# SyncE's issue list reordered around the accumulator's store and reload

**Profile.** One profiled execution on the slowest core, in us unless ns is written; L12 is line 12 of the kernel. 1 busy time (PEld: TensorE's weight loads), 2 busy tenths in 40 slices (PEclk: granted clock), 3 DMA queues, 4 the chain that ended last, 5 costly groups with the idle time before them and its releaser, 6 DMA issues.

```text
span 2679.7 us, 64693 instructions
## 1 busy us (share of the span) xinstructions
PE 2379.3 (89%) x15361; PEld 2113.0 (79%) x15361; DVE 1902.8 (71%) x5856; ACT 1132.2 (42%) x2707; POOL 1853.3 (69%) x2078
## 2 busy tenths in 40 slices
PE   2789999999779999999887999999978999999998
PEld 1678888888768888888676888888867888988883
DVE  7677777677666777777665777677766787777766
ACT  3344444444434444444443444444444444444435
POOL 6567777678557777777574877677755788777770
PEclk7899999999989999999998999999999999999999
DMA  8867767667666667777765676666766666666663
GB/s 259 258 194 202 208 199 204 201 196 219 207 195 185 203 199 203 203 206 206 236 182 175 197 210 205 198 198 198 220 211 199 194 198 197 201 194 192 200 172 114
DMA packets 735236, 538.43 MB, mean 201 GB/s; under 512 B 90800, under 2 KB 650304, under 8 KB 734912
## 3 DMA queue, kind: packets, MB, share of 16 engines
q1 hardware_dynamic: 537600, 330.21, 41.8%
q0 software_dynamic: 49696, 134.83, 17.5%
q10 hardware_dynamic: 147680, 70.84, 9.3%
HBM read 492.53 MB, written 47.19 MB: 201 GB/s over the span
## 4 chain that ended last, share of the span: by engine, by line
SPq 47%; issue 19%; PE 12%; DMA 10%; DVE 7%; ACTq 2%; ACT 2%; POOL 1%; DVEq 0%; POOLq 0%
SPq L290 37%; DMA accd<-ACC 8%; SPq L286 6%; PE pF L1112 4%; PE pO L1202 3%; PE pS L1112 2%; ACTq L290 1%; DVE PB L839 1%; SPq L335 1%; SPq L277 1%; PE pPT L1183 1%; DVE QU L873 1%; DMA STAGE<-in_wo 1%; SPq L328 1%; PE pO L1203 1%
## 5 line engine op out<-in xcount | busy, mean ns | idle before, releaser
L533 POOL DMA_INDIRECT VV<-in_vc,IDXC x1024 | 1043.9, 1019 | 411.4 <-issue 347.3
L652 ACT ACTIVATE PB<-PB,BIAS 128x544 f32<-128x544 f32 x512 | 384.3, 751 | 813.8 <-DVE BIAS L839 805.5
L1202 PEld LDWEIGHTS pO<-PTS,VV 128*128 128x128 f32 x4096 | 543.0, 198 | 195.5 <-DVE OTL L822 163.6
L1202 PE MATMUL pO<-PTS,VV 128*128 128x128 f32 x4096 | 573.6, 285 | 136.1 <-DVE OTL L822 134.6
L839 DVE CUSTOM_DVE_ANT_0 PB<-pS,MASK 128x544 f32<-128x544 f32 x512 | 369.4, 722 | 324.6 <-PE pS L1112 316.8
L1112 PE MATMUL pS<-KK,QTH 128*128 128x288 f32 (+1 forms) x2048 | 470.1, 319 | 48.3 <-DMA KK<-kd 35.3
L1112 PE MATMUL pF<-WH,XH 128*128 128x512 f32 x768 | 319.9, 416 | 65.4 <-DVE WL L822 40.9
L1112 PEld LDWEIGHTS pS<-KK,QTH 128*128 128x128 f32 x2048 | 333.0, 197 | 55.4 <-issue 55.1
L1183 PE MATMUL pPT<-IDENT,PB 128*128 128x128 f32 x2048 | 317.4, 279 | 4.1 <-DVE PB L854 2.1
L554 POOL TENSOR_TENSOR RSTD<-RV,EXPO 128x4 f32<-128x4 f32 (+1 forms) x192 | 187.9, 979 | 190.9 <-DVE RV L877 189.2
L1112 PE MATMUL pF<-WH,XL 128*128 128x512 f32 x768 | 316.5, 412 | 0.0
(11 more groups left out here) (104 smaller groups left out, 3975.7 us busy)
## 6 DMA issues: line engine op xcount, KB each, us to landing
KK<-kd SPq DMA_DIRECT2D x3088, 64.0 KB
KK<-kd ACTq DMA_DIRECT2D x1008, 64.0 KB
VV<-in_vc,IDXC POOLq DMA_INDIRECT x1024
ACC<-accd SPq DMA_DIRECT2D x64, 256.0 KB, 2.8
accd<-ACC SPq DMA_DIRECT2D x64, 256.0 KB
XR<-in_xT SPq DMA_DIRECT2D x63, 256.0 KB
TAB<-tabd SPq DMA_DIRECT2D x63, 256.0 KB
kd<-KOUT SPq DMA_DIRECT2D x26, 512.0 KB
```

The costliest lines, as they stand in the source:

```text
L533: nc.gpsimd.indirect_dma_start(out=VV[:, b, blk, :], out_offset=None, in_=vc, in_offset=bass.IndirectOffsetOnAxis(ap=IDXC[:, par, n:n + 1] ...
L652: nc.scalar.activation(PB[:, u % 2, :], PB[:, u % 2, :], ACT.Exp, bias=BIAS[:, u:u + 1], scale=-1.0, accum_out=RSUM[:, u:u + 1]).then_inc( ...
L1202: mm(pO[:, 0:P], VV[:, b, k, hk * D:(hk + 1) * D], PTS[:, u % 2, k, :], start=(k == 0), stop=False)
```

**Starting point.**

| | before |
| --- | --- |
| median of 3 runs | 2676.39 us (2675.63 to 2681.27) |
| the profiled execution, its own time | 2681.93 us |
| its span in the profile | 2679.7 us |
| granted TensorE clock, mean | 0.955 |
| busy: PE, DVE, POOL, ACT | 89%, 71%, 69%, 42% |
| chain that ended last, by engine | SPq 47%, issue 19%, PE 12%, DMA 10%, DVE 7% |
| chain that ended last, by line | SPq L290 37%, DMA accd<-ACC 8%, SPq L286 6%, PE pF L1112 4% |
| DMA, mean of the span | 201 GB/s |

**Computes.**

```python
def attention(x, Wq, Wk, Wv, Wo, q_norm_w, k_norm_w, k_cache, v_cache, block_table, cache_seqlens):
    q, k = rope(rmsnorm(x @ Wq.T, q_norm_w), pos), rope(rmsnorm(x @ Wk.T, k_norm_w), pos)
    v = x @ Wv.T
    k_all = concat([k_cache[block_table], k])        # 512 cached + 32 new keys a sequence
    v_all = concat([v_cache[block_table], v])
    scores = einsum('bqhd,bkhd->bhqk', q, k_all) * SCALE      # 4 query heads share a key head
    probs = softmax(where(valid, scores, -1e30))
    return einsum('bhqk,bkhd->bqhd', probs, v_all).reshape(B, S, HQ * D) @ Wo.T

def second(x, session_ids, channel_counts, seq_lens, W_sess, b_sess, W2, b2):
    h = gelu(einsum('bct,bch->bht', x * cmask, W_sess[session_ids]) + b_sess[session_ids])
    return (einsum('bht,hs->bst', h, W2) + b2) * tmask

x = x + attention(x, ...)
x = x + second(x, ...)
```

**Modification.** The wait for a landed store becomes a function of its own, `acc_kept`, and stands with the reload `acc_in` behind key batch 0 of the next tile. Key batch 3 is issued in two halves: the first ahead of the loads of `TAB` and `XR`, the second behind them. The store comes ahead of the load into `KIN` or the store of `KOUT`. At the start and the end of a pass, weight pieces stand between halves of key batches.

```diff
--- before.py
+++ after.py
@@ -340,6 +340,8 @@
                 sp.dma_start(accd[bass.ds(p + 1, 1), bass.ds(t, 1)].rearrange("a b p n -> p (a b n)"), ACC[:, :])\
                     .then_inc(d_out, 16)
 
+            def acc_kept(T):
+
                 sp.wait_ge(d_out, (T + 1) * 16)
 
                 sp.sem_inc(s_step, 1)
@@ -405,27 +407,43 @@
                 load_k(sp, p, t, b, lo, hi)
 
             def tile(p, T, t, par, ahead, nxt, c):
+                def more_wo(n):
+
+                    sp.wait_ge(v_wol, p * QH + 2 * n)
+                    load_wo(p, n)
+
                 if ahead == 0 and nxt:
 
                     sp.wait_ge(t_qt, T * 3 + 3)
 
                     sp.sem_inc(s_step, 1)
+                    for k in (2, 3):
+                        load_w(sp, p + 1, k)
+                keys(p, T, t, 3, 0, NPP // 2)
                 if ahead or nxt:
 
                     sp.wait_ge(g_rope, T * 3 + 3)
                     load_tab(t + 1 if ahead else 0)
-                    if ahead == 0:
-                        for k in (2, 3):
-                            load_w(sp, p + 1, k)
-                        sp.wait_ge(v_wl, pieces(p + 1, 0))
-                        load_w(sp, p + 1, 4)
                     if ahead >= 2 or nxt:
 
                         sp.wait_ge(v_xl, T + 2)
                         load_x(sp, t + 2 if ahead >= 2 else 1 - ahead)
+                if ahead == 0 and nxt:
+                    sp.wait_ge(v_wl, pieces(p + 1, 0))
+                    load_w(sp, p + 1, 4)
+                if known(t) == 1:
+                    more_wo(1)
+                keys(p, T, t, 3, NPP // 2, NPP)
                 if ahead == 1 and nxt:
                     load_w(sp, p + 1, 0)
-                keys(p, T, t, 3)
+                if ahead == 0 and nxt:
+                    sp.wait_ge(v_wl, pieces(p + 1, 1))
+                    load_w(sp, p + 1, 5)
+                if known(T) == 1:
+
+                    sp.wait_ge(d_x0, 16)
+                elif known(T) != 0:
+                    acc_out(*((p - 1, T - 2, t + NT - 2) if known(t) in (0, 1) else (p, T - 2, t - 2)))
                 if c is not None and par == 0:
 
 
@@ -438,39 +456,24 @@
 
                     sp.wait_ge(v_kl, c - (AHEAD - 1))
                     store_k(sp, c, KOUT[:, :, :, :, :])
-                if known(T) == 1:
-
-                    sp.wait_ge(d_x0, 16)
-                elif known(T) != 0:
-                    if known(t) in (0, 1):
-                        acc_out(p - 1, T - 2, t + NT - 2)
-                    else:
-                        acc_out(p, T - 2, t - 2)
+                if ahead == 0 and nxt:
+
+
+                    sp.wait_ge(d_kd, (p * CHUNKS + 2 * CHUNKS) * 16)
+                p1, t1 = (p, t + 1) if ahead else (p + 1, 0)
+                if ahead or nxt:
+                    keys(p1, T + 1, t1, 0, 0, NPP // 2)
+                    if known(t) == 1:
+                        more_wo(2)
+                    keys(p1, T + 1, t1, 0, NPP // 2, NPP)
                 if known(T) != 0:
+                    if known(T) != 1:
+                        acc_kept(T - 2)
                     if known(t) == 0:
                         acc_in(p - 1, NT - 1)
                     else:
                         acc_in(p, t - 1)
-
-                def more_wo(n):
-
-                    sp.wait_ge(v_wol, p * QH + 2 * n)
-                    load_wo(p, n)
-
-                if known(t) == 1:
-                    more_wo(1)
-                if ahead == 0 and nxt:
-                    sp.wait_ge(v_wl, pieces(p + 1, 1))
-                    load_w(sp, p + 1, 5)
-
-
-                    sp.wait_ge(d_kd, (p * CHUNKS + 2 * CHUNKS) * 16)
                 if ahead or nxt:
-                    p1, t1 = (p, t + 1) if ahead else (p + 1, 0)
-                    keys(p1, T + 1, t1, 0, 0, NPP // 2)
-                    if known(t) == 1:
-                        more_wo(2)
-                    keys(p1, T + 1, t1, 0, NPP // 2, NPP)
                     if known(t) == 1:
                         more_wo(3)
                     if ahead == 0:
@@ -490,10 +493,12 @@
                     for k in range(4):
                         l1_tile(k, k)
                     acc_out(p, T - 1, t - 1)
+                    acc_kept(T - 1)
                     acc_in(p, t)
 
             def after(T):
                 acc_out(NP - 1, T - 1, NT - 1)
+                acc_kept(T - 1)
 
             pairs(sp, tile, after)
```

**After the run.** The edit saved 5.4% of the run time.

The changed kernel takes 2533.25 us (median of 4 runs, 2532.45 to 2535.67) against 2678.83 us before, measured beside it (median of 4, 2675.63 to 2681.61): a ratio of 0.9463, with a 95% interval from 0.9444 to 0.9482, or 146 us less. The profiled execution's span is 2530.6 us, the mean granted clock 0.974.

The account below looks back on a forecast made before the run. SyncE's issue list bounds the kernel before, TensorE after: 2236 us for 64 tiles, about 165 for start and final layer and 120 for weight changes give about 2520, plus 20 for hiccups: 2540 us, between 2475 and 2620.

Parts of the forecast that it names:

- SyncE sets the pace and the landing wait lengthens its list: Attention tiles: SyncE's queue holds 47% of the span's chain; its wait for the store to land is 223.9 us in 64 waits.
- the wait is worth 3.5 us a tile: Between accumulator store and reload: 16 key loads of about 9 us put there make the 3.5 us wait vanish.
- TensorE then takes over at 34.9 us a tile: Attention part: about 238 matmuls a tile at TensorE's undisturbed pace, hence 34.9 us a tile, 2236 us for 64 tiles.
- The window that gave the 34.9 us: Profile stretch of the kernel before in which TensorE, undisturbed, ran 504 matmuls in 74 us, against 455 in an ordinary stretch.
- The prediction's 36.5 us a tile before: SyncE's time between two accumulator stores in the kernel before, forecast to fall by about 2.5 to 3 us.
- SyncE's list would take about 33.5 us a tile: SyncE's issue list from store to store after the change, within about 1.5 us a tile of TensorE's pace.
- the split of key batch 3 costs SyncE about 1 us a tile: One more start of a key batch, sized by the 1.0 us between the reload's issue and the next key load.
- the weight changes stay about as they were: Three weight changes, each some 40 us short of TensorE's pace, add 120 us; earlier weight pieces may give back a little.
- The strongest way to the other side: Reload about 5 us later delays the next projection: 1.5 us a tile, about 2770 us; slower overall had chance 0.07.
- the assumed pace: TensorE's undisturbed pace in the attention tiles, 34.9 us a tile, applied to all 64 tiles.
- 20 us had been set aside: Allowance over the whole run for hiccups in SyncE or TensorE reaching the other, added to about 2520 us.
- the sum: Whole kernel: attention tiles 2236 us, start and final layer about 165 us, weight changes 120 us; about 2520 us.

**Why the prediction was right, and where it was off.**

The main cause of the 146 us is the wait for the accumulator's store in SyncE's list: 223.9 us in 64 waits before, 6.4 us after. With the wait and the reload alone moved behind key batch 0, and no other part of the change, the kernel took 2550.81 us, 129 us less. The other 17 us need the rest of the reordering, mainly at the start (288.0 to 277.6 us) and at the weight changes (726.2 to 714.7 us).

- That SyncE sets the pace and the landing wait lengthens its list: right. Its share of the chain of waits fell from 47% to 4% and TensorE's rose from 12% to 45%. Another explanation, that the load into `KIN` stood too late and held up ScalarE, was tried by moving this load alone: 2660.17 us, 20 us less, with TensorE's waits for keys up from 35.3 to 59.6 us.
- That the wait is worth 3.5 us a tile and TensorE then takes over at 34.9 us a tile: right in the last pass (35.06 us a tile, from 37.10), too good for the other passes, whose steady tiles, ten in the middle of each pass, take 36.27 us (from 38.62). The window that gave the 34.9 us lies in the last pass. In the other passes of the changed kernel TensorE itself alternates: from the first scores product of a tile to that of the next it takes 37.0 and 34.5 us by turns, in the last pass 35.1 us each time. What makes the slow half wasn't tried; the work on `KIN` and `KOUT`, which the last pass hasn't, is a candidate. The prediction's 36.5 us a tile before was the fast half of such a pair: the tile after it took 37.9 us, and others 40 us.
- That SyncE's list would take about 33.5 us a tile, 1.5 us less than TensorE: too short, since it left out a stop. At the end of each turn of the loop over pairs of tiles SyncE's queue stood still for 2.4 to 3.5 us in passes 1 to 3, in every kernel run. In the kernel before with the split alone, SyncE's time in 27 of the steady tiles, less its waits for semaphores, was 34.9 us a tile, of which 1.3 us were this stop. Against the 35.6 us a tile that the changed kernel takes there, SyncE is ahead by less than 1 us (an estimate over two kernels).
- That the split of key batch 3 costs SyncE about 1 us a tile: too much, and it gives more than it costs. With the wait in place the split alone left the steady tiles at 38.82 us against 38.62 us; without the wait it changed them by 0.1 us (36.27 against 36.36 us with the batch whole). Over the whole kernel it gives: with the batch whole again the changed kernel took 2548.83 us, 15.6 us more. The start of a batch was mis-sized: from the load of `XR` to the first key load it was 1.50 us with 16 page numbers to read and is 0.90 us with 8, so that a second start adds about 0.3 us (twice 0.90 less 1.50, an estimate from these two gaps) and not 1.0 us. SyncE's time without waits and loop stops agrees: 33.4 us a steady tile before, 33.6 us with the split alone.
- That the weight changes stay about as they were, some 40 us each over TensorE's pace: off. Their 18 tiles, six around each, went from 763.4 to 714.7 us, or 16 us less at each change; above 18 tiles of 34.9 us that is 86 us in all instead of 120 us.
- The strongest way to the other side, a reload that lands too late, didn't come about: on the matching tiles the reload came 12.1 us after the store instead of 4.4 us, 7.7 us later where about 5 us were forecast (1498.56 against 1486.43 us, and 1588.33 against 1583.97 us), and TensorE ran 497 matmuls in 74 us all the same.

Added up by stages, the errors were of opposite sign: steady tiles 41 us over the assumed pace (30 times 36.27 less 34.9), where 20 us had been set aside, and weight changes 34 us under the sum. Part of this is where the stages are cut: the last of each ten steady tiles takes 41.8 to 42.4 us and belongs by its length to the weight change. Counted there, the other 27 take 35.62 us each, 19 us over the assumed pace in all, and the weight changes 108 us. The terms then nearly fit. But the 20 us had been set aside for hiccups between SyncE and TensorE, and what they covered was TensorE's own slower pace outside the last pass; that the forecast of 2540 us lies 7 us from the result owes something to luck.

What the prediction didn't see is that the parts overlap. With everything else of the change kept and only the wait and reload put back, the kernel took 2566.64 us, 113 us less than before, though the wait was there again with 153.2 us. Two of those parts were run by themselves. The store issued ahead of `KIN`'s load or `KOUT`'s store gave 74 us, since the store then lands sooner and the wait shrinks to 128.0 us. The split of batch 3 gave 38 us, in the last pass and at the weight changes; in the last pass SyncE's stop at the loop's end fell from some 3 us to 0.25 us with it, and no run shows why. The parts cut the same lateness of SyncE, and once TensorE is the limit a further cut brings nothing in the steady tiles; so no part has a share of its own, and the 129 us say only what the first one taken brings. Not tried is the order of the weight pieces alone, nor why the split, beside the early store, makes the steady tiles with the wait in place slower (37.45 against 36.65 us).

The Trainium skill, "DMA: Bandwidth & Descriptors", section "Queues, rings and completion order", says that each DMA engine takes a queue's descriptors in order and that a transfer's semaphore increment lands only after every earlier write of that engine. By this a store issued behind other transfers signals later, and the trace agrees: 4.24 us from store to reload behind `KIN`'s load, 3.23 us ahead of it.

**What to carry to other kernels.**

Where an engine that issues transfers in order is the limit, look in its timeline for the wait on its own transfer, and put independent issues between the transfer and that wait; issuing the transfer first among its neighbours already takes part of the wait away. Before adding up such moves, ask which of them is still on the path when the others are in: here parts worth 129, 74 and 38 us alone, with the weight pieces beside them, came to 146 us together. Before a gap in the issuing engine's list is put down to the transfer behind it, look what the engine's queue was doing there: here it stood at the end of a loop, and moving transfers about it only moved the gap. Whether it is worth removing is told by which engine waits for it in the same tiles.

**What the runs showed of the hardware.**

- Issuing was SyncE's load, and not the transfers: 16 key loads of 64 KB took 8.2 to 9.6 us of SyncE's time, while the 16 DMA engines were busy 69% before and 73 to 75% after in two windows of 74 us. The Trainium skill, "DMA: Bandwidth & Descriptors", section "Issuing engines are not separate DMA queues", calls the time to initiate a transfer usually small relative to the transfer itself; for these loads the measurement says otherwise: a load took about 0.52 us to issue, and 48 of them fill about 25 us of a tile of 36 us, while its packets took about 0.22 us of the 16 DMA engines (an estimate from the page of the kernel before, where the queue moved 330.21 MB in 41.8% of the span).
- The reload that waits for a 256 KB store is issued 3.2 to 3.5 us after the store when key loads alone stand ahead of the store, and 4.2 to 4.9 us when a transfer of 256 or 512 KB was issued just ahead (means of 23 tiles each, in the kernel with the store issued first and in the kernel before).
- At the end of the loop over pairs of tiles SyncE's queue stood still for 2.4 to 3.5 us each time it branched back, in passes 1 to 3 of all eight kernels; the other engines' queues, which branch in the same loop, went on within 0.3 us. In the last pass SyncE's stop was 0.24 to 0.27 us in the three kernels that split key batch 3 and 2.4 to 3.8 us in the other five. No run shows why.
- The granted clock rose from 0.955 to 0.974 on the mean. In the stretch from 466 to 540 us it went from 0.95 to 1.00, where TensorE is now busy for 72.4 of 74 us instead of 68.7.
